# A TensorE-filled ramp on eight cores: the ramp's filler matmuls of ones taken out after the first eight

### What is the reference?

```python
x = x + conv3x3(sign(gn(x)), sign(w))            # 64 x 64 pixels, 32 channels, SAME
y = gn(x)
# channels 0..15: attention in windows of 8 x 8 pixels, 4 heads
q, k, v = split(y[..., :16] @ w_qkv.T + b_qkv)
x1 = softmax(q * 4 ** -0.5 @ k.T + pos_emb) @ v
# channels 16..31: 2D FFT, new amplitude and phase, inverse FFT, abs
f = rfft2(y[..., 16:])
amp, pha = abs(f) * amp_w + amp_b, angle(f) * pha_w + pha_b
x2 = abs(irfft2(amp * cos(pha) + 1j * amp * sin(pha)))   # small terms left out
x = x + concat(x1, x2) @ proj_w.T + proj_b
```

### Which lines change?

Of the 49 filler matmuls 31 go: 27 in the ramp and the 4 at the start of turn 0. The first 8 of the ramp and the 10 in the tail stay. Nothing else moves, no wait is changed, and the result is the same.

```diff
             def ramp():
                 warm(8)
                 transpose_in(0)
-                warm(4)
                 pe.wait_ge(sm["early_in"], 16)
                 mean(0)
-                warm(3)
                 for s in range(S):
                     conv(0, s)
                 transpose_in(1)
-                warm(4)
                 mean(1)
                 mean_of_means(0)
-                warm(4)
                 mean_of_squares(0)
-                warm(6)
                 project_qk(0)
                 pe.wait_ge(sm["mid_in"], 16)
                 select(0)
@@
                 dft_cols(0, 0)
                 dft_cols(0, 1)
-                warm(4)
                 mean_of_means(1)
-                warm(2)
                 mean_of_squares(1)
                 scores(0, 0)
@@
                 run(tasks, at("l13 l14 l11 s15 l14"), cur, lambda: inverse_kx(cur, 1))
-                run(tasks, at("f0 f0 f0 f0 f0"), start, lambda: warm(4, 1))
                 run(tasks, at("f12 l13 l11 l14 l14"), nx2, lambda: mean_of_squares(nx2))
```

### What does the profiler show before the change?

The page is one execution under the profiler, slowest core; times in us unless marked ns, Lnnn a source line. Parts: engine busy times, 40 slices in busy tenths (PEclk is TensorE's granted clock), DMA queues, the critical chain, the costliest instruction groups (busy, mean ns, idle before and its releaser), DMA issues.

```text
span 225.2 us, 5728 instructions; the slowest of 8 cores (217.3 to 225.2 us)
## 1 busy us (share of the span) xinstructions
PE 199.4 (89%) x2187; PEld 156.2 (69%) x2187; DVE 181.4 (81%) x367; ACT 158.5 (70%) x287; POOL 101.4 (45%) x164
## 2 busy tenths in 40 slices
PE   6579598987999959999999999989999998999990
PEld 1335356756758846998768879978888887878670
DVE  1035497976999967799999999999879999997971
ACT  2238535397889884699886789679989988977400
POOL 0001041589287870637365566458836381530000
PEclk9999999999999997999999999999999999999999
DMA  3990049895389993007199930199990000003003
GB/s 75 274 321 21 5 133 275 148 256 77 70 300 222 210 190 42 3 1 231 64 242 216 242 42 3 28 303 210 222 224 3 3 0 4 0 4 70 26 0 93
DMA packets 24763, 27.33 MB, mean 121 GB/s; under 512 B 14048, under 2 KB 19552, under 8 KB 24736
## 3 DMA queue, kind: packets, MB, share of 16 engines
q1 hardware_dynamic: 24128, 26.51, 49.3%
q10 hardware_dynamic: 608, 0.46, 0.9%
HBM read 17.78 MB, written 9.18 MB: 120 GB/s over the span
## 4 chain that ended last, share of the span: by engine, by line
PE 33%; DVE 24%; DMA 14%; issue 9%; ACT 5%; SPq 4%; POOL 0%; DVEq 0%; ACTq 0%; POOLq 0%
DMA qk_op<-qk_rows 9%; PE t_ps L674 7%; PE s_ps L663 7%; DMA qk_rows<-qk_blocks 5%; DVE smax L1288 5%; PE o_ps L685 4%; DVE prob L1297 4%; DVE att_r L1321 3%; DVE qk_blocks L1229 3%; PE s_ps L666 3%; PE a_ps L641 3%; PE a_ps L709 3%; SPq L385 2%; PE a_ps L650 2%; SPq L386 2%
## 5 line engine op out<-in xcount | busy, mean ns | idle before, releaser
L900 ACT ACTIVATE prob<-prob 128x512 f32<-128x512 f32 x64 | 40.3, 630 | 15.2 <-DVE prob L1297 14.8
L1288 DVE TENSOR_REDUCE smax<-s_ps 128x8 f32<-128x512 f32 x64 | 43.2, 675 | 7.3 <-PE s_ps L666 7.0
L1297 DVE TENSOR_TENSOR prob<-s_ps,smax 128x512 f32<-128x512 f32 x64 | 43.8, 684 | 1.5
L906 ACT ACTIVATE probT<-t_ps 128x512 f32<-128x512 f32 x64 | 37.7, 589 | 9.9 <-PE t_ps L674 9.4
L663 PE MATMUL s_ps<-c_ident,c_middle 128*128 128x128 f32 x256 | 40.9, 283 | 3.9 <-DMA qk_op<-qk_rows 3.8
L674 PE MATMUL t_ps<-c_ident,prob 128*128 128x128 f32 x256 | 40.0, 279 | 4.2 <-ACT probT L906 3.4
L663 PEld LDWEIGHTS s_ps<-c_ident,c_middle 128*128 128x128 f32 x256 | 29.0, 145 | 11.3 <-issue 5.3
L674 PEld LDWEIGHTS t_ps<-c_ident,prob 128*128 128x128 f32 x256 | 27.5, 142 | 8.4 <-issue 5.6
L666 PE MATMUL s_ps<-qk_op 96*128 96x128 bf16 x256 | 25.1, 220 | 0.0
L685 PE MATMUL o_ps<-probT,v_op 128*32 128x128 f32 x512 | 20.8, 279 | 0.3 <-ACT probT L906 0.3
L666 PEld LDWEIGHTS s_ps<-qk_op 96*128 96x128 bf16 x256 | 20.0, 98 | 0.8
(11 more groups left out here) (152 smaller groups left out, 405.4 us busy)
## 6 DMA issues: line engine op xcount, KB each, us to landing
qk_op<-qk_rows SPq DMA_DIRECT2D x24, 256.0 KB, 9.3
qk_rows<-qk_blocks SPq DMA_DIRECT2D x9, 512.0 KB, 4.8
qk_op<-qk_rows SPq DMA_DIRECT2D x6, 512.0 KB, 7.5
out<-out_sb SPq DMA_DIRECT2D x8, 256.0 KB, 6.4
xin<-x SPq DMA_DIRECT2D x6, 256.0 KB, 7.7
qk_op<-qk_rows SPq DMA_DIRECT2D x8, 192.0 KB, 6.1
qk_rows<-qk_blocks SPq DMA_DIRECT2D x3, 384.0 KB, 5.9
c_last<-in_last SPq DMA_DIRECT2D x1, 913.0 KB, 11.5
```

Of the source, the lines that this page charges most:

```text
L900: a(prob[:, u % RING, :], prob[:, u % RING, :], ACT.Exp).then_inc(sm["prob_ready"], 1)
L906: a(probT[:, (CH * i + u) % PROBT_BUFFERS, :], t_ps[:, :], ACT.Copy).then_inc(sm["probT_ready"], 1)
L1288: st.did(v_.tensor_reduce(smax[:, u % 2, :], seg, AX.X, ALU.max))
L1297: v_.tensor_tensor(prob[:, u % RING, :].rearrange("p (a j) -> p a j", j=TOK), seg, smax[:, b, :].unsqueeze(2).to_broadcast([P, 2 * R, TOK] ...
```

### How fast was the old version?

| what | value |
|---|---|
| time, median of 3 | 226.76 us (226.08 to 227.4) |
| profiled execution: its own time | 227.01 us |
| profiled execution: span of the slowest core (core 6) | 225.2 us |
| spans of the eight cores | 217.3 to 225.2 us |
| TensorE / VectorE / ScalarE / GpSimd busy | 89% / 81% / 70% / 45% |
| matmuls of ones | 49, 15.1 us busy |
| chain that ended last: PE, DVE, DMA | 33%, 24%, 14% |
| `qk_op<-qk_rows`, `qk_rows<-qk_blocks` in that chain | 9%, 5% |
| mean granted TensorE clock, core 6 | 0.990 |

### What happened to the run time?

Change in run time: +1.8%.

The changed kernel is slower: 231.25 us median (228.81 to 231.88) against 226.71 us (226.08 to 227.4). The medians lie 4.5 us apart, the means 4.1 us; the ratio is 1.018 with a 95% interval of 1.010 to 1.026. So the kernel is slower, and whether it is so by more or less than 2% is open. Run again later on another chip it gave 1.0178 (1.0125 to 1.0231).

What follows compares the result with a forecast made beforehand. One chain through all engines was taken to bound the ramp. Loss of 3.4 to 4.6 us less 0.9 us gain gave 2.5 to 3.7 us at the split, 2.4 us at the end: 229.2 us, range 226.7 to 231.6 us.

Steps and rivals of the forecast that it cites:

- What the fillers hold up is small, 0.9 us: Ramp chain without fillers: 0.6 us earlier behind the first transposes, 0.3 us before the mean of squares; gain 0.9 us.
- The convolution starts at half clock, 1.7 to 2.4 us more: First convolution, twelve matmuls of 2.66 us at full clock: starts at clock 0.50, 1.7 to 2.4 us more.
- The stretch behind it becomes nearly empty, so the projection runs at half clock, 1.4 to 1.9 us more: q/k projection, 1.98 us in the chain, behind a nearly empty 18 to 23.4 us: 1.4 to 1.9 us more.
- The small matmuls lose 0.3 us: Small matmuls of the ramp, also at half clock: some 0.3 us more.
- 2.5 to 3.7 us later at the split: Split behind the projection: loss of 3.4 to 4.6 us less the 0.9 us gain, 2.5 to 3.7 us later.
- Most reach the end, less some slack: 2.4 us: From the split, DMA and the turns follow, so most of the lateness reaches the end: 2.4 us.
- The way to the other side: Rival: first transposes and mean raise the clock before the convolution, it holds; 225.9 us, within 0.5%; chance of same 0.16.

Runs made afterwards that it cites:

- the pure delay: The kernel before with 27 fillers in place of 6 ahead of the projection, clock kept at its upper level; ratio 1.011 (1.0022 to 1.0199), 230.01 us.

### Why was the prediction right, and where its sum was short?

The main cause of the measured outcome: without the fillers TensorE ran two pieces of the ramp's serial chain at 1.2 GHz in place of 2.4, and most of the lateness reached the end. The first convolution took 5.12 us in place of 2.84 and the q/k projection 3.64 in place of 1.93 (medians of eight cores). The convolution started 0.3 us earlier, but the projection ended 3.7 us later, counted from the first transpose (20.70 against 16.97), and the first scores that wait for the DMA trips started 3.3 us later (48.75 against 45.48). The time rose from 226.7 to 231.3 us by the medians and by 4.1 us in the means, ratio 1.018 (1.010 to 1.026).

- "What the fillers hold up is small, 0.9 us." Too large. The mean behind the first transposes did start earlier: on one core of each trace 3.46 us behind the first transpose became 2.84 us, the 0.6 us forecast. The start of the convolution gained only 0.3 us by medians (6.12 to 5.84). The mean matmuls themselves now ran at half clock (0.56 us in place of 0.28 to 0.43), and from their start to that of the convolution it was 3.0 us in place of 2.8 (medians). The other 0.3 us, for the four fillers ahead of the mean of squares, was nothing: from the mean of means to the mean of squares it was 1.14 us before (19.92 to 21.06) and 1.14 us after (21.44 to 22.58). The chain of waits named the fillers for 0.89 us, but VectorE's three small steps ran beside them and ended just as late.
- "The convolution starts at half clock, 1.7 to 2.4 us more." Right: 2.3 us more. With the seven fillers before it put back alone, the convolution was at 2.84 us on five of eight cores and the kernel at 1.0077 (1.0041 to 1.0114) times the time before, in place of 1.018.
- "The stretch behind it becomes nearly empty, so the projection runs at half clock, 1.4 to 1.9 us more." Right: 1.7 us more. With the fourteen fillers of that stretch alone put back, the projection was at 1.93 us on every core and the kernel at 1.0084 (1.0039 to 1.013).
- "The small matmuls lose 0.3 us." Between the end of the convolution and the projection core 3 lost nothing (6.08 us, as in the kernel before) and core 0 lost 0.5 us (6.55); the median lost 0.2 us.
- "2.5 to 3.7 us later at the split." The projection ended 3.7 us later, the upper end of it, since the gain was 0.3 us and not 0.9.
- "Most reach the end, less some slack: 2.4 us." Right in kind: this passes on about three quarters of the middle of the sum. With the projection merely delayed by 3.9 us at full clock, the spans of the cores grew by 3.1 us in the mean over all runs (225.0 against 221.9 us), four fifths. But the changed kernel's grew by more than four fifths of its 3.7 us, which is 3.0 us: by 4.3 us (226.2 against 221.9 us), and on another chip by 3.8 us (225.4 against 221.7 us). So the sum was short in two places: the gain was 0.6 us too large, and some 0.8 to 1.3 us that arise behind the ramp were not in it.
- The forecast was 229.2 us and the median 231.25 us, 0.35 us inside the upper end of the range. That the range held it owes as much to its width as to the sum.
- The way to the other side, that transposes and mean raise the clock alone, did not happen: the convolution took at least 4.2 us on every core in both traces of the changed kernel.

That it is the work of the fillers and not their presence was shown by keeping all of them but streaming 1 column in place of 512: convolution 4.59 us, projection 3.53 us by medians, ratio 1.0145 (1.0084 to 1.0206), 0.3% from the changed kernel on the same chip. The Trainium skill, "TensorE: Matmul & The Clock Gate", Part 1, "What's actually happening", says that the default state is throttled and activity releases the throttle. The trace agrees: with 7 one-column matmuls taking 0.29 and 0.22 us in place of four and three full ones, the first three matmuls of the convolution took 1.44 us in place of 0.83.

Open: what adds the last microsecond. A part of it is likely to be the last ten fillers: left out alone they gave 1.0036 (0.9994 to 1.0078), and the mean span of the cores was 0.6 us longer (222.5 against 221.9 us, give or take 0.5 us). A second candidate is the wait for the DMA trips. Before, three of the eight cores did not wait there, and they ended 210.6 to 211.2 us behind their first transpose; the five that waited ended at 213.0 to 217.0 us. In the changed kernel's first trace all eight waited and ended at 217.2 to 218.4 us, so against the waiting cores alone the loss there is 3.2 us by medians (217.6 against 214.4). Behind that wait the clock also fell at 55 to 59 us on 3 and 4 of the 8 cores in the two traces of the changed kernel; before, it fell on 1 of 8, at 53 us. This is one such core of the second trace:

```profile
57.99 0.66 PE L663 MATMUL s_ps<-c_ident,c_middle 128*128 128x128 f32 x4 [3.64 <-DMA qk_op<-qk_rows]
58.48 0.39 PE L666 MATMUL s_ps<-qk_op 96*128 96x128 bf16 x4
58.71 0.89 PE L674 MATMUL t_ps<-c_ident,prob 128*128 128x128 f32 x4
59.39 1.06 PE L663 MATMUL s_ps<-c_ident,c_middle 128*128 128x128 f32 x4
```

Behind a wait of 3.64 us, four matmuls take 0.66 us and soon after 1.06 us. In that trace the four cores with such a fall needed 169.9 us from there to the end, the other four 168.5 us (medians); in the first trace the two sorts differ by 0.1 us. So its price isn't settled, and no run took it alone.

### What carries over to other kernels?

A filler that shows as busy in the chain of waits is not thereby a cost: look at what else must end before the next real instruction, and at the clock that the real work behind it gets. In a serial ramp, price the half clock piece by piece, as the duration of each piece on the chain at one clock against the other, and pass four fifths or more of the sum on to the end (3.1 of 3.9 us in the pure delay, 3.8 to 4.3 us of cores' spans for 3.7 us here) unless a wait with measured slack stands in between. Fillers have to do work: of 1 column they left both pieces slow (4.59 and 3.53 us), of 512 columns they did not. And each idle stretch needs its own: with only the seven ahead of the convolution, the projection, which starts 9 us behind the convolution's start, still took 3.3 to 3.6 us.

### What did the runs show of the hardware that was not expected?

The granted clock of the windows can read 1.00 while TensorE runs at half rate. In the kernel with the fourteen fillers between the convolution and the projection put back, core 0, windows:

```profile
12.00:15.00 3.00, 1.51 (x4) 0.58 (x5) 0.90 (x2) 1.39 (x3) 0.00 (x0) 1.00 0.99 357
15.00:18.00 3.00, 3.00 (x11) 1.25 (x10) 1.39 (x2) 0.00 (x0) 0.00 (x0) 1.00 0.98 190
```

The timeline of the same core there:

```profile
13.49 1.44 PE L538 MATMUL a_ps<-signs,conv_w 128*128 128x512 bf16 x3 [2.46 <-ACT signs L816]
14.72 1.49 PE L542 MATMUL a_ps<-edge_signs,conv_w 128*128 128x512 bf16 x3
16.00 1.31 PE L538 MATMUL a_ps<-signs,conv_w 128*128 128x512 bf16 x3
```

In those windows groups of three convolution matmuls took 1.44, 1.49 and 1.31 us against 0.83 us at full clock. The same holds for core 6 before, whose four fillers at 9.92 us took 1.91 us in this window:

```profile
9.00:12.00 3.00, 3.00 (x13) 2.02 (x12) 0.00 (x0) 1.56 (x5) 0.00 (x0) 1.00 1.08 257
```

In the cores where this was seen the trace showed no low clock any earlier; the duration of a known matmul is the surer reading. The Trainium skill, "TensorE: Matmul & The Clock Gate", Part 1, "Seeing it yourself", warns that the records of clock changes have been observed to be unreliable on trn2; these rows agree.

The last ten of the 31 fillers, near turn 0, hold the clock where TensorE looks busy anyhow: in six traces without them the clock fell between 36 and 48 us on 19 of 48 cores, in two traces with them on none of 16, though one window before such a fall has PE at 2.12 of 3 us. Up to 63 us it is 33 of 48 cores against 1 of 16, and lateness alone doesn't do it: the kernel with the pure delay had no such fall, and the one that lacks only the ten, with its ramp on time, had six. And the same kernel gives different cores different ramps: with the first seven fillers put back alone the convolution took 2.84 us on five cores and 4.2 to 4.5 us on three, and in the kernel with the pure delay it took 4.30 us on one core of eight, with every filler in its place.
